# Filling the q and k stacks of a sparsemax attention by transfers within the chip

### What is the reference?

```python
B, T, C = x.shape                     # 8, 512, 128; H = 16, hd = 8
q, k, v = split(x @ w_attn + b_attn)  # each to (B, H, T, hd)
att = einsum('bhqd,bhkd->bhqk', q, k) / sqrt(hd)
att = where(causal, att, -inf)
att = sparsemax(att)                  # max(z - tau, 0), tau from the sorted row
y = einsum('bhqk,bhkd->bhqd', att, v) @ w_proj + b_proj
x = layernorm(x + y)
x = layernorm(x + experts(x))
```

### What was edited?

The stores, their HBM tensors and the loads from HBM go. The columns of the q and k weights and biases are permuted on the way in, so that partition d x 16 + h of a part holds dim d of head h (before: h x 8 + d). Each part is then copied directly into the stack, by 18 transfers per batch (two stacks, nine pairs of parts), each to 8 rows that lie 9 partitions apart, in 128 pieces of 1 KB. The rows of the stack are in another order, the same for q and k. The first write to a part's buffer in the next batch waits for the transfers instead of for the stores.

```diff
-            LOADS = 16 * (PARTS + PARTS * PARTS)
+            SPREAD = 16 * 2 * PARTS * PARTS
...
-            def store_parts(b):
-
-                for i in range(PARTS):
-                    if i == 0:
-                        sp.wait_ge(pre_act, 8 * b.n + 5)
-                    elif i == 1:
-                        sp.wait_ge(pre_act, 8 * b.n + 8)
-                    else:
-                        sp.wait_ge(pre_pool, 4 * b.n + 4)
-                    for j, dst in enumerate((q_parts, k_parts)):
-                        to = bass.AP(dst.tensor, (b.n * PARTS + i) * (C * T), [[T, H], [H * T, HD], [1, T]])
-                        sp.dma_start(to, parts[j][:, i, :]).then_inc(stored, 16)
...
-                sp.wait_ge(stored, 96 * b.n + 96)
                 if b.n < 2:
                     sp.wait_ge(rows_of_ones, b.n + 1)
                 else:
                     sp.wait_ge(av_done, 12 * (b.n - 2) + 12)
-                for w in range(PARTS):
-                    src = bass.AP(k_parts.tensor, base, [[H * T, PARTS * HD], [1, H * T]])
-                    sp.dma_start(k_st[p][24 * w:24 * w + 24, :], src).then_inc(stacks[p], 16)
-                for u in range(PARTS):
-                    src = bass.AP(q_parts.tensor, base + u * C * T, [[H * T, HD], [1, H * T]])
-                    for w in range(PARTS):
-                        row = 24 * u + HD * w
-                        sp.dma_start(q_st[p][row:row + HD, :], src).then_inc(stacks[p], 16)
+
+                def spread(stack, u, w, src):
+
+                    rows = stack[PARTS * u + w:KROWS:PARTS * PARTS, :]
+                    sp.dma_start(rows.rearrange("d (h t) -> d h t", t=T), src).then_inc(stacks[b.p], 16)
+
+                for part in range(PARTS):
+                    if part == 0:
+                        sp.wait_ge(pre_act, 8 * b.n + 5)
+                    elif part == 1:
+                        sp.wait_ge(pre_act, 8 * b.n + 8)
+                    else:
+                        sp.wait_ge(pre_pool, 4 * b.n + 4)
+                    for other in range(PARTS):
+                        spread(q_st[b.p], part, other, parts[0][:, part, :])
+                        spread(k_st[b.p], other, part, parts[1][:, part, :])
...
-                if j == 0:
-                    act.wait_ge(stored, 96 * b.n)
+                if j == 0 and b.n:
+                    act.wait_ge(stacks[1 - b.p], SPREAD * ((b.n + 1) // 2))
...
+    by_dim = _np.arange(C).reshape(H, HD).T.reshape(-1)
+    columns = _np.concatenate([by_dim, C + by_dim, _np.arange(2 * C, 3 * C)])
+    laid_out = dict(inputs, L0_attn_w_attn=inputs["L0_attn_w_attn"][:, columns],
+                    L0_attn_b_attn=inputs["L0_attn_b_attn"][columns])
```

More of the change, by code:

```diff
@@ L152, in project @@
         yield add("project_v", b)
-        add("second_parts", b)
-        yield add("store_parts", b)
+        yield add("second_parts", b)
     def choose(b):
@@ L269, in program @@
 def program(nc, x, w_attn, b_attn, w_proj, b_proj, router_w, expert_bias, w1, w2, w3, sw1, sw2, sw3, out):
-    q_parts = nc.dram_tensor("q_parts", (B, PARTS, C, T), BF16).ap()
-    k_parts = nc.dram_tensor("k_parts", (B, PARTS, C, T), BF16).ap()
     gates_dram = nc.dram_tensor("gates_t", (NT * NE, P), F32).ap()
@@ L397, in program @@
         pre_pool = sem("pre_pool")
-        stored = sem("stored")
         stacks = [sem(f"stacks{i}") for i in range(2)]
@@ L536, in load_stacks @@
                     sp.wait_ge(av_done, 12 * (b.n - 2) + 12)
-                p = b.p
-                base = b.n * (PARTS * C * T)
-                for w in range(PARTS):
-                    src = bass.AP(k_parts.tensor, base, [[H * T, PARTS * HD], [1, H * T]])
-                    sp.dma_start(k_st[p][24 * w:24 * w + 24, :], src).then_inc(stacks[p], 16)
-                for u in range(PARTS):
-                    src = bass.AP(q_parts.tensor, base + u * C * T, [[H * T, HD], [1, H * T]])
-                    for w in range(PARTS):
-                        row = 24 * u + HD * w
-                        sp.dma_start(q_st[p][row:row + HD, :], src).then_inc(stacks[p], 16)
+                def spread(stack, u, w, src):
[11 more added lines that the diff above has]
+                        spread(k_st[b.p], other, part, parts[1][:, part, :])
             def turn_tau(b):
@@ L571, in scale_out @@
                 sp.dma_start(out[b.n].rearrange("(t p) c -> p t c", p=P), f_summed[:]).then_inc(sent, 16)
-            each(sp, dict(project_x=project_x, store_parts=store_parts, load_stacks=load_stacks,
+            each(sp, dict(project_x=project_x, load_stacks=load_stacks,
                           turn_tau=turn_tau, load_residual=load_residual, turn_gates=turn_gates,
@@ L732, in scores @@
                 if r == 0:
-                    pe.wait_ge(stacks[p], LOADS * b.pair + LOADS)
+                    pe.wait_ge(stacks[p], SPREAD * b.pair + SPREAD)
                     pe.wait_ge(consts, CONSTS)
@@ L1207 @@
     arrays, args = {}, []
+    by_dim = _np.arange(C).reshape(H, HD).T.reshape(-1)
+    columns = _np.concatenate([by_dim, C + by_dim, _np.arange(2 * C, 3 * C)])
+    laid_out = dict(inputs, L0_attn_w_attn=inputs["L0_attn_w_attn"][:, columns],
+                    L0_attn_b_attn=inputs["L0_attn_b_attn"][columns])
     for name in _INS:
-        a = _np.ascontiguousarray(inputs[name])
+        a = _np.ascontiguousarray(laid_out[name])
         arrays[f"in_{name}"] = a
```

### What did one profiled run look like?

The page is one execution under the profiler, slowest core; times in us unless marked ns, Lnnn a source line. Parts: engine busy times, 40 slices in busy tenths (PEclk is TensorE's granted clock), DMA queues, the critical chain, the costliest instruction groups (busy, mean ns, idle before and its releaser), DMA issues. The chain is left out here.

```text
span 889.9 us, 12891 instructions
## 1 busy us (share of the span) xinstructions
PE 622.6 (70%) x3780; PEld 361.5 (41%) x3781; DVE 640.1 (72%) x2613; ACT 373.9 (42%) x817; POOL 401.1 (45%) x555
## 2 busy tenths in 40 slices
PE   3067129926977498769877997788745886789565
PEld 1033004412435254346445544554433434556254
DVE  7049968896799488968897889698965889332132
ACT  2020004702553167426743674377321753476543
POOL 4020002512247453686359545854662527934233
PEclk9999999955899699999979998999786999989878
DMA  5525000140045000720072017201610020020020
GB/s 157 100 53 104 3 1 26 38 99 23 13 135 97 9 25 18 197 38 23 17 197 42 26 50 170 44 15 68 148 24 15 13 96 1 15 96 13 1 108 12
DMA packets 30973, 51.83 MB, mean 58 GB/s; under 512 B 5040, under 2 KB 27696, under 8 KB 27696
## 3 DMA queue, kind: packets, MB, share of 16 engines
q1 hardware_dynamic: 30896, 50.94, 23.7%
HBM read 42.02 MB, written 8.52 MB: 57 GB/s over the span
## 5 line engine op out<-in xcount | busy, mean ns | idle before, releaser
L1007 DVE MAX8 top<-s_ps 128x8 f32<-128x64 f32 (+4 forms) x1920 | 312.4, 236 | 103.2 <-PE s_ps L742 101.6
L923 ACT ACTIVATE p_t<-t_ps 128x512 f32<-128x512 f32 x320 | 180.9, 596 | 82.0 <-PE t_ps L788 77.4
L740 PE MATMUL s_ps<-k_st,q_st 72*128 72x128 bf16 (+3 forms) x512 | 154.6, 344 | 57.3 <-DMA q_st<-q_parts 41.0
L651 POOL TENSOR_SCALAR_AFFINE_SELECT p_t<-p_t 128x512 f32<-128x512 f32 x128 | 98.1, 780 | 143.8 <-ACT p_t L923 138.7
L788 PE MATMUL t_ps<-q_st,k_st 75*128 75x384 bf16 (+3 forms) x512 | 121.5, 311 | 13.6 <-ACT p_t L923 10.7
L694 POOL TENSOR_TENSOR hid<-hid,gate 128x256 f32<-128x256 f32 x128 | 108.3, 847 | 44.4 <-DVE hid L1188 24.0
L680 POOL TENSOR_TENSOR hid<-silu,lin 128x256 f32<-128x256 f32 x108 | 99.3, 920 | 51.5 <-ACT lin L951 51.0
L742 PE MATMUL s_ps<-mask_q,ident 128*128 128x128 bf16 x512 | 115.5, 243 | 0.0
L740 PEld LDWEIGHTS s_ps<-k_st,q_st 72*128 72x128 bf16 x512 | 53.1, 104 | 149.3 <-DVE top L1007 82.7
L801 PE MATMUL y_ps<-p_t,v_pad 128*32 128x512 f32 (+3 forms) x1024 | 96.5, 479 | 17.9 <-POOL p_t L651 17.9
L858 PE MATMUL t_ps<-hid,wd 128*128 128x256 f32 x216 | 72.4, 417 | 38.3 <-POOL hid L694 37.6
(11 more groups left out here) (149 smaller groups left out, 1031.6 us busy)
## 6 DMA issues: line engine op xcount, KB each, us to landing
gate<-gates_t SPq DMA_DIRECT2D x16, 1024.0 KB, 5.9
k_st<-k_parts SPq DMA_DIRECT2D x24, 384.0 KB
q_st<-q_parts SPq DMA_DIRECT2D x72, 128.0 KB
q_parts<-parts SPq DMA_DIRECT2D x24, 128.0 KB, 6.5
k_parts<-parts SPq DMA_DIRECT2D x24, 128.0 KB, 6.1
x_in<-in_L_attn_x SPq DMA_DIRECT2D x8, 256.0 KB, 2.9
x_res<-in_L_attn_x SPq DMA_DIRECT2D x8, 256.0 KB, 2.9
out<-f_summed SPq DMA_DIRECT2D x8, 256.0 KB, 2.2
```

What stands on the lines that cost most here:

```text
L651: last = nc.gpsimd.affine_select(out=on_diagonal, in_=on_diagonal, compare_op=ALU.is_ge, fill=0.0, base=0, pattern=[[0, 4], [1, P]], chann ...
L740: nc.tensor.matmul(bank[:, 0:w], q_st[p][0:KROWS, h * T + qt * P:h * T + qt * P + P], k_st[p][0:KROWS, h * T:h * T + w], start=True, stop= ...
L923: nc.scalar.activation(dst, src, ACT.Relu).then_inc(p_ready, 1)
L1007: last = nc.vector.max(top[:, r, k, :], s_ps[(b.n * ROWSETS + r) % SBANKS][:, k:w:count])
```

### How fast was the old version?

| | |
|---|---|
| time, median of 3 runs | 892.93 us (891.14 to 898.29) |
| profiled execution: its time / its span | 891.88 us / 889.9 us |
| busy: TensorE / VectorE / ScalarE / GpSimd | 622.6 / 640.1 / 373.9 / 401.1 us |
| DMA bytes, all queues | 51.83 MB |
| score matmuls (L740): idle before them, of it until a stack load | 57.3 us, 41.0 us |

### What was predicted before the run?

The prediction took the filling of the q and k stacks to bound the kernel where the change acts. Its sum was 892.9 - 22 - 4 = 867 us, between 856 and 882 us 8 times in 10.

### Did it help?

The edit saved 3.1% of the run time.

The changed kernel takes 866.98 us (median of 4 runs, 865.84 to 869.71) against 895.0 us for the kernel before (median of 4 runs, one more than in the table above): a ratio of 0.9693, 95% interval 0.9642 to 0.9743. The span of the profiled execution went from 889.9 to 864.6 us, so 25.3 us are to be found in the two traces (one execution each).

A forecast was written before the change was run, and what follows sets the result against it.

The forecast's parts named there:

- the first wait of 33.6 us: First batch: TensorE idles 33.60 us before its first score matmul at 49.12 us, of 41.0 us lost to stack loads.
- the start moves 22 us: First batch: transfers issued from 13.41 us on, the last landed at about 27 us, 22 us earlier than before.
- 4 us come from the third batch and 0 to 4 from the others: Later fills would end near 196 instead of 204.6 us, under the sort: 4 us in the third batch, perhaps 0 to 4 elsewhere.
- the fill is faster because the round trip through HBM is dropped: Filling of the q and k stacks: no stores and no wait for them, so transfers can be issued from 13.41 us on.
- pieces of 1 KB cost what they cost in the stores, 61 ns: Stack transfers: each 1 KB piece was taken to cost the 61 ns found for the stores' 768 pieces.
- The way to a slower end: On-chip writes take 200 ns a piece, fill 29 us, six later batches lose 7 us each: about 930 us; slower by over 1%: 0.08.
- 2,304 pieces on 16 engines are 9 us, less than the 11 us of issuing: Each fill: moving 2,304 pieces on 16 engines takes about 9 us, less than 18 issues at about 0.6 us, 11 us.
- the two terms of the sum: Savings taken from 892.9 us: 22 us at the first batch's fill and 4 us in the third batch, giving 867 us.

### Why was the prediction right, and which of its reasons was not?

The main cause: the first batch's stacks are full 20.4 us earlier (first score matmul at 28.70 instead of 49.12 us), and nothing covered that wait. More than half of it is not owed to leaving HBM but to the rows being 9 partitions apart. With that part alone and HBM kept, the loads took 15.6 instead of 27.1 us, the first score matmul came at 37.57 us, 11.55 us earlier, and the kernel took 876.4 us. The rest, down to 867.0, is owed to the stores and the wait for them going. Without that part, on chip into neighbouring rows, the kernel took 990.7 us.

- **That the first wait of 33.6 us is what matters, and the start moves 22 us: right.** It moved by 20.4 us, and with only the first batch put back to HBM, 18.1 us of delay at the first score matmul gave 18.1 us of delay at the end of the profiled span.
- **That 4 us come from the third batch and 0 to 4 from the others: right, at the low end.** Measured at the transfer of each batch's thresholds, the lead of the changed kernel over the one before grew from 21.3 to 25.7 us between batches 1 and 2 and then stayed, 24.8 us in batch 8. The other later fills were hidden by the sort already.
- **That the fill is faster because the round trip through HBM is dropped: incomplete.** The prediction never asked why 2.36 MB took 27.1 us to load. Half of the data went in nine loads of eight neighbouring rows each, and these took 17.9 us at 66 GB/s, 0.48 x 17.90 x 16 / 1,152 KB = 119 ns a KB; three loads of 24 rows moved the other half in 7.3 us. With HBM kept and every load on rows 9 apart, a KB took 45 ns. The new fill takes 15.3 us, as long as those loads: moving within the chip is no faster, it only begins 8.6 us earlier, because no store goes ahead of it.
- **That pieces of 1 KB cost what they cost in the stores, 61 ns: near, by luck of the layout.** They took 50 ns with rows 9 apart, 70 ns with rows 3 apart and 153 ns with neighbouring rows. The stores could not tell this, since they wrote HBM. The way to a slower end that the prediction named, 200 ns a piece and about 930 us, is close to what this very change becomes if only the rows are left next to each other: TensorE then waited for seven fills, 135.3 us in all, and the kernel took 990.7 us.
- **That 2,304 pieces on 16 engines are 9 us, less than the 11 us of issuing: wrong.** The DMA share during a fill is 0.47 to 0.49, which is what eight of sixteen engines at full work give, and 288 pieces at 50 ns are 14.4 us on each. With issuing split over two queues it ended 2.2 us earlier, and the first score matmul still came at 28.91 us. The error cost only 1.7 us of the forecast (28.7 against 27), since issuing and moving overlap.

That 866.98 us meets the predicted 867 to the digit is luck: the two terms of the sum were 20.4 and 4.4 us where 22 and 4 stood, and the runs of either kernel spread over 4 to 7 us.

The Trainium skill bears on two of these points. Its page "DMA: Bandwidth & Descriptors", section "Why a DMA increments its semaphore by 16 and not by 1", says that a transfer runs on the largest number of engines up to 16 that divides the slowest dimension of both sides; for 8 rows that is eight, and for 24 rows twelve. The trace agrees: in the first fill of the kernel before, the DMA share was 0.76 during the loads of 24 rows and 0.48 during those of 8, and of their 16 KB pieces twelve and then eight were under way at once. Its page "SBUF — State Buffer", section "Door 1: The DMA port swizzle", says that four consecutive partitions lie behind one DMA port, and gives about 27 GB/s for a port. By that page eight neighbouring rows reach two ports and 24 reach six, an estimate of 54 and 162 GB/s. The trace agrees with the second (162 GB/s) and with the order of 153, 70 and 50 ns; eight neighbouring rows got more than the estimate, 60 GB/s on chip (second fill), 66 and 86 GB/s from HBM (first and third fill), and why they did was not tested. That ports are the mechanism is the page's word; the runs show the dependence on the rows.

### What carries over to other kernels?

When a transfer writes a few whole rows, look at which partitions the rows are: eight rows 9 partitions apart were filled three times as fast here as eight neighbours, and rows 3 apart were in between. A permutation of rows that both operands of a matmul share does not change what it computes and, with HBM kept, took the first load from 27.1 to 15.6 us; test it alone before a path is rebuilt. And divide a transfer's work by the engines that the DMA share shows working, not by sixteen: here eight, for transfers of 8 rows.

### What did the runs show of the hardware that was not expected?

- On chip, the same 2,304 pieces of 1 KB took 50, 70 or 153 ns each by the spacing of the eight target rows (9, 3, 1).
- Rows of 16 KB from HBM took 45 ns a KB into rows 9 apart, slightly less than pieces of 1 KB within the chip, and 119 ns into eight neighbouring rows in the first batch.
- Loads of 24 neighbouring rows from HBM moved 162 GB/s at a DMA share of 0.76, loads of 8 neighbouring rows 66 GB/s at 0.48, in one and the same fill.
- An issue on the queue took 0.6 us, but up to 3.3 us when the engines were behind, with neighbouring rows on chip.
